# Masked graph attention with layer norm: the copies that finish the transpose are shared out anew, and the adjacency loads move to another queue

## The edit

The 16 copies of a chunk are dealt out anew: GpSimd 7, ScalarE 2 (new), DMA 7, VectorE none. In the first chunk and the last four (`HELPED`) they are GpSimd 6, ScalarE 3, DMA 5, VectorE 2. The adjacency loads past the first seven leave ScalarE's queue for SyncE's, directly behind the chunk's own moves, each in two halves with a semaphore each. At the start the values are loaded per chunk with a semaphore for each, and the sixth and seventh adjacency chunks are asked for ahead of three quarters of the values. VectorE's `norm` of a pair comes two units later.

```diff
-    BY_POOL = ((0, 0), (1, 1), (2, 2), (3, 3), (0, 1), (1, 2), (2, 3), (3, 0))
-    BY_DVE = ((1, 0), (3, 2))
-    BY_DMA = ((0, 2), (2, 0), (1, 3), (3, 1), (0, 3), (2, 1))
-    MOVES = 16 * len(BY_DMA)
     SCALE = 1.0 / TEMPERATURE
     assert GROUPS * UNITS == STEPS and ALL_GROUPS == ALL_STEPS
+
+
+    POOL_MOVES = ((0, 0), (1, 1), (2, 2), (3, 3), (0, 1), (1, 2), (2, 3))
+    ACT_MOVES = ((1, 0), (3, 2))
+    DMA_MOVES = ((0, 2), (2, 0), (1, 3), (3, 1), (0, 3), (2, 1), (3, 0))
+    HELPED = [k for k in range(ALL_CHUNKS) if k == 0 or k >= ALL_CHUNKS - CHUNKS]
+
+    def by_pool(k):
+        return POOL_MOVES[:6] if k in HELPED else POOL_MOVES
+
+    def by_act(k):
+        return ACT_MOVES + DMA_MOVES[6:] if k in HELPED else ACT_MOVES
+
+    def by_dve(k):
+        return POOL_MOVES[6:] + DMA_MOVES[5:6] if k in HELPED else ()
+
+    def by_dma(k):
+        return DMA_MOVES[:5] if k in HELPED else DMA_MOVES
+
+    def moves_landed(k):
+        return 16 * sum(len(by_dma(j)) for j in range(k % TURNED, k + 1, TURNED))
 
     with ExitStack() as ctx:
 
@@ -103,8 +119,9 @@
 
         weight_landed = sem("weight_landed")
         inputs_landed = [sem(f"inputs_landed{c}") for c in range(CHUNKS)]
-        values_landed = sem("values_landed")
-        adj_landed = [sem(f"adj_landed{s}") for s in range(SLOTS)]
+        values_landed = [sem(f"values_landed{i}") for i in range(CHUNKS)]
+        first_adj_landed = [sem(f"first_adj_landed{s}") for s in range(SLOTS)]
+        adj_landed = [[sem(f"adj_landed{s}_{t}") for t in range(2)] for s in range(SLOTS)]
         moved = [sem(f"moved{s}") for s in range(TURNED)]
         xt_landed = [sem(f"xt_landed{i}") for i in range(2)]
         x_landed = [sem(f"x_landed{i}") for i in range(2)]
@@ -123,6 +140,7 @@
         exp_done = sem("exp_done")
         blocks_turned = sem("blocks_turned")
         pool_moved = sem("pool_moved")
+        act_moved = sem("act_moved")
         dve_moved = sem("dve_moved")
         steps_summed = sem("steps_summed")
         sum_copied = sem("sum_copied")
@@ -168,21 +186,31 @@
             def load_x(p):
                 sp.dma_start(x_sb[:, p % 2, :, :], rows_of(x, p)).then_inc(x_landed[p % 2], 16)
 
+            def load_first_adj(k):
+                sp.dma_start(ring[:, k, :, :], adj_chunk(k)).then_inc(first_adj_landed[k], 16)
+
             def load_adj(k):
-                sp.dma_start(ring[:, k, :, :], adj_chunk(k)).then_inc(adj_landed[k], 16)
-
-            def load_values():
+                j = k - SLOTS
+                sp.wait_ge(moved[j % TURNED], moves_landed(j))
+                sp.wait_ge(act_moved, j + 1)
+                sp.wait_ge(pool_moved, j + 1)
+                if j in HELPED:
+                    sp.wait_ge(dve_moved, HELPED.index(j) + 1)
+                for t in range(2):
+                    sp.dma_start(ring[:, k % SLOTS, t, :],
+                                 adj_chunk(k)[:, t, :]).then_inc(adj_landed[k % SLOTS][t], 16)
+
+            def load_values(i):
                 by_part = values.rearrange("(i c b l) n -> c l i b n", c=4, b=BLOCKS, l=Q)
                 for c in range(4):
-                    for i in range(CHUNKS):
-                        sp.dma_start(values_sb[c * Q : (c + 1) * Q, i, :, :],
-                                     by_part[c][:, i, :, :]).then_inc(values_landed, 16)
+                    sp.dma_start(values_sb[c * Q : (c + 1) * Q, i, :, :],
+                                 by_part[c][:, i, :, :]).then_inc(values_landed[i], 16)
 
             def move(k):
                 sp.wait_ge(blocks_turned, 2 * k + 2)
                 if k >= TURNED:
                     sp.wait_ge(steps_summed, CHUNK_STEPS * (k - TURNED + 1))
-                for a, c in BY_DMA:
+                for a, c in by_dma(k):
                     sp.dma_start(turned(k, a, c), quadrant(k, a, c)).then_inc(moved[k % TURNED], 16)
 
             def store(p):
@@ -192,26 +220,30 @@
             sp.dma_start(weight_sb[:, :], weight_t).then_inc(weight_landed, 16)
             load_inputs(0)
             load_xt(0)
-            load_adj(0)
+            load_first_adj(0)
             load_inputs(1)
-            load_adj(1)
+            load_first_adj(1)
             load_inputs(2)
             load_inputs(3)
+            load_first_adj(2)
+            load_first_adj(3)
             load_xt(1)
-            load_adj(2)
-            load_adj(3)
-            load_adj(4)
-            load_values()
+            load_values(0)
+            load_first_adj(4)
+            for k in (SLOTS - 2, SLOTS - 1):
+                sp.wait_ge(keys_made, KEYS // 2 * (k - SLOTS + 3))
+                load_first_adj(k)
+            for i in range(1, CHUNKS):
+                load_values(i)
             load_x(0)
             load_x(1)
             sp.wait_ge(query_ready, 1)
             load_xt(2)
-            for k in (SLOTS - 2, SLOTS - 1):
-                sp.wait_ge(keys_made, KEYS // 2 * (k - SLOTS + 3))
-                load_adj(k)
             for k in range(ALL_CHUNKS):
                 p, c = divmod(k, CHUNKS)
                 move(k)
+                if k + SLOTS < ALL_CHUNKS:
+                    load_adj(k + SLOTS)
                 if c == 0 and p >= 2:
                     store(p - 2)
                 if c == 1 and p >= 2:
@@ -262,9 +294,13 @@
                 if q == 0 and p >= 2:
                     pe.wait_ge(y_ready, p - 1)
                 if j == 0:
-                    pe.wait_ge(moved[k % TURNED], MOVES * (k // TURNED + 1))
+                    pe.wait_ge(moved[k % TURNED], moves_landed(k))
                     pe.wait_ge(pool_moved, k + 1)
-                    pe.wait_ge(dve_moved, k + 1)
+                    pe.wait_ge(act_moved, k + 1)
+                    if k < CHUNKS:
+                        pe.wait_ge(values_landed[k], 16 * 4)
+                    if k in HELPED:
+                        pe.wait_ge(dve_moved, HELPED.index(k) + 1)
                 for b in (2 * j, 2 * j + 1):
                     probs = cols_of[:, k % TURNED, :, :, b * Q : (b + 1) * Q].rearrange("p t a m -> p (t a) m")
                     last = pe.matmul(sum_ps[p % 2][:, 0, :], values_sb[:, k % CHUNKS, b, :], probs,
@@ -289,7 +325,6 @@
                             make_keys(h)
             pe.wait_ge(consts_ready, 2)
             pe.wait_ge(keys_ready, KEYS)
-            pe.wait_ge(values_landed, 16 * 4 * CHUNKS)
             for s in range(ALL_STEPS):
                 if s + LEAD < ALL_GROUPS:
                     scores(s + LEAD)
@@ -309,8 +344,10 @@
 
             def mask(g):
                 k = g // 2
-                if g % 2 == 0:
-                    act.wait_ge(adj_landed[k % SLOTS], 16 * (k // SLOTS + 1))
+                if k < SLOTS:
+                    act.wait_ge(first_adj_landed[k], 16)
+                else:
+                    act.wait_ge(adj_landed[k % SLOTS][g % 2], 16 * (k // SLOTS))
                 nc.scalar.activation(unit(g), ring[:, k % SLOTS, g % 2, :], ACT.Relu,
                                      bias=BIG, scale=-BIG).then_inc(mask_ready, 1)
 
@@ -322,11 +359,13 @@
                                      scale=SCALE,
                                      accum_out=unit_sum[:, p % 3, t, c : c + 1]).then_inc(exp_done, 1)
 
-            def load_adj(k):
-                act.wait_ge(moved[(k - SLOTS) % TURNED], MOVES * ((k - SLOTS) // TURNED + 1))
-                act.wait_ge(pool_moved, k - SLOTS + 1)
-                act.wait_ge(dve_moved, k - SLOTS + 1)
-                nc.scalar.dma_start(ring[:, k % SLOTS, :, :], adj_chunk(k)).then_inc(adj_landed[k % SLOTS], 16)
+            def move(k):
+                act.wait_ge(blocks_turned, 2 * k + 2)
+                if k >= TURNED:
+                    act.wait_ge(steps_summed, CHUNK_STEPS * (k - TURNED + 1))
+                for a, c in by_act(k):
+                    last = nc.scalar.activation(turned(k, a, c), quadrant(k, a, c), ACT.Copy)
+                last.then_inc(act_moved, 1)
 
             for h in range(3):
                 keys_high(h)
@@ -337,11 +376,11 @@
                         keys_high(h)
             for g in range(ALL_UNITS):
                 exp(g)
-                k = (g - 5) // 2
-                if g % 2 and 0 <= k < ALL_CHUNKS - SLOTS:
-                    load_adj(k + SLOTS)
                 if g + MASK_LEAD < ALL_UNITS:
                     mask(g + MASK_LEAD)
+                if g % 2 == 0 and g:
+                    move(g // 2 - 1)
+            move(ALL_CHUNKS - 1)
 
         @block.vector
         def _(dve):
@@ -377,7 +416,7 @@
                 dve.wait_ge(blocks_turned, 2 * k + 2)
                 if k >= TURNED:
                     dve.wait_ge(steps_summed, CHUNK_STEPS * (k - TURNED + 1))
-                for a, c in BY_DVE:
+                for a, c in by_dve(k):
                     last = nc.vector.tensor_copy(turned(k, a, c), quadrant(k, a, c))
                 last.then_inc(dve_moved, 1)
 
@@ -445,15 +484,16 @@
                 if p >= 0 and u == 0:
```

(7 more changed lines are left out.)

## The computation

```python
# x: 6144 x 128 f32, adj: 6144 x 6144 int32 (0/1), inp: 6144 x 128, weight: 128 x 128
anchor_adj = einsum('md,de,ne->mn', x, weight, inp)
scores = where(adj > 0, anchor_adj, NEG_PAD)
atten = softmax(scores / 0.07, axis=1)
y = x + atten @ inp
out = (y - mean(y)) / sqrt(var(y) + 1e-5)        # over the 128 columns
```

## Baseline

| what | value |
|---|---|
| time, median of 3 runs | 1003.47 us |
| the profiled execution: its own time, and its span | 1002.42 us, 1000.6 us |
| TensorE matmul busy | 939.9 us (94%) |
| VectorE busy | 887.8 us (89%) |
| GpSimd busy | 739.6 us (74%) |
| ScalarE busy | 584.3 us (58%) |
| matmul busy from 200 to 400 us | 195.06 us, granted clock 1.00 |
| matmul busy from 50 to 75 us | 18.34 us, granted clock 0.76 |
| matmul busy from 975 to 1001 us | 12.91 us, granted clock 0.80 |
| mean share of the 16 DMA engines, 200 to 400 us | 0.77 |
| ScalarE waits for adjacency, 200 to 800 us | 220.5 us in 61 waits |

### One profiled run, no edit

The page is one execution under the profiler, slowest core; times in us unless marked ns, Lnnn a source line. Parts: engine busy times, 40 slices in busy tenths (PEclk is TensorE's granted clock), DMA queues, the critical chain, the costliest instruction groups (busy, mean ns, idle before and its releaser), DMA issues. The chain is left out here.

```text
span 1000.6 us, 12380 instructions
## 1 busy us (share of the span) xinstructions
PE 939.9 (94%) x4104; PEld 769.3 (77%) x4104; DVE 887.8 (89%) x1092; ACT 584.3 (58%) x589; POOL 739.6 (74%) x872
## 2 busy tenths in 40 slices
PE   7779999999999999999999999999999999999875
PEld 4568877877887878788888778787887787787764
DVE  4789898898998988998989989989989899899862
ACT  4575665656565656566565656565666656565620
POOL 1157787687877877877878778778778787787793
PEclk9979999999999999999999999999999999999987
DMA  9977777787877877877878778778778677786431
GB/s 363 265 260 215 236 223 226 212 261 213 247 227 228 240 215 234 232 236 208 261 214 246 229 226 246 211 237 227 241 207 265 209 242 233 222 250 204 131 87 34
DMA packets 95887, 224.24 MB, mean 224 GB/s; under 512 B 12240, under 2 KB 70736, under 8 KB 95824
## 3 DMA queue, kind: packets, MB, share of 16 engines
q10 hardware_dynamic: 24208, 139.99, 43.4%
q1 hardware_dynamic: 71616, 83.47, 30.9%
HBM read 163.64 MB, written 3.15 MB: 167 GB/s over the span
## 5 line engine op out<-in xcount | busy, mean ns | idle before, releaser
L488 POOL COPY cols_of<-ring 32x768 f32<-32x768 f32 x768 | 690.3, 899 | 219.2 <-DVE ring L374 181.9
L270 PE MATMUL sum_ps<-cols_of,values_sb 128*128 128x256 f32 x2304 | 594.1, 383 | 29.0 <-POOL cols_of L488 12.9
L270 PEld LDWEIGHTS sum_ps<-cols_of,values_sb 128*128 128x128 f32 x2304 | 434.4, 190 | 124.6 <-DMA cols_of<-ring 24.6
L314 ACT ACTIVATE ring<-ring 128x1536 f32<-128x1536 int32 x192 | 283.5, 1478 | 334.1 <-DMA ring<-adj_dram 334.1
L359 DVE CUSTOM_DVE_ANT_0 ring<-score_ps,ring 128x1536 f32<-128x1536 f32 x192 | 334.9, 1744 | 18.2 <-ACT ring L314 8.1
L253 PE MATMUL score_ps<-keys_hi,query_hi 128*128 128x512 f32 x576 | 326.6, 567 | 19.7 <-DVE unit_max L359 19.7
L374 DVE STREAM_TRANSPOSE ring<-ring 128x1536 f32<-128x1536 f32 x192 | 340.1, 1772 | 0.1
L321 ACT ACTIVATE ring<-ring,exp_bias 128x1536 f32<-128x1536 f32 x192 | 300.2, 1564 | 23.8 <-DVE exp_bias L369 23.6
L255 PE MATMUL score_ps<-keys_hi,query_lo 128*128 128x512 f32 x576 | 228.2, 396 | 0.0
L254 PE MATMUL score_ps<-keys_lo,query_hi 128*128 128x512 f32 x576 | 226.7, 394 | 0.0
L381 DVE COPY cols_of<-ring 32x768 f32<-32x768 f32 x192 | 158.5, 825 | 4.6
(11 more groups left out here) (22 smaller groups left out, 98.5 us busy)
## 6 DMA issues: line engine op xcount, KB each, us to landing
ring<-adj_dram ACTq DMA_DIRECT2D x89, 1536.0 KB, 8.0
cols_of<-ring SPq DMA_DIRECT2D x576, 96.0 KB, 5.8
ring<-adj_dram SPq DMA_DIRECT2D x7, 1536.0 KB, 13.4
ring<-inputs_t_dram SPq DMA_DIRECT2D x4, 768.0 KB, 11.9
xt_sb<-x_t_dram SPq DMA_DIRECT2D x24, 128.0 KB, 4.3
values_sb<-values_dram SPq DMA_DIRECT2D x16, 192.0 KB, 7.5
x_sb<-x_dram SPq DMA_DIRECT2D x24, 128.0 KB, 6.0
out_dram<-out_sb SPq DMA_DIRECT2D x24, 128.0 KB, 4.9
```

The costliest lines, as they stand in the source:

```text
L270: last = pe.matmul(sum_ps[p % 2][:, 0, :], values_sb[:, k % CHUNKS, b, :], probs, start=q == 0 and b == 0, stop=q == STEPS - 1 and b == BL ...
L314: nc.scalar.activation(unit(g), ring[:, k % SLOTS, g % 2, :], ACT.Relu, bias=BIG, scale=-BIG).then_inc(mask_ready, 1)
L488: last = nc.gpsimd.tensor_copy(turned(k, a, c), quadrant(k, a, c))
```

## A guess before measuring

The prediction took TensorE to bound the steady state, with VectorE close behind. From 1003.5 us it took 18 (middle), 7 (end) and 6 (start), giving 972 us, expected between 955 and 991.

## On the chip

Run time went up by 4.9%.

The changed kernel takes 1051.94 us (median of 4 runs, 1050.71 to 1053.73) against 1003.24 us for the kernel before: a ratio of 1.0486, 95% interval 1.0466 to 1.0505. It is slower by 4.9%. The profiled execution took 1050.71 us, with a span of 1048.9 us.

A forecast was written before the change was run, and what follows sets the result against it.

The forecast's parts named there:

- VectorE running ahead: Steady state: VectorE loses about 2.2 us a chunk, runs ahead of TensorE and transposes earlier, so copies land before the sums.
- the middle: Steady-state chunks: a gap of some 0.34 us a chunk, near 30 us over 88 chunks, of which 18 us counted back.
- The other side: SyncE, waiting before the next chunk's moves, lets them land late: 0.3 us more a chunk, about 1019 us; chance 0.10 slower.
- the 9.5 us that TensorE needs: TensorE's chunk in steady state: 9.36 us for its steps, about 9.5 us with the pair's small products.
- moves and loads that collide: DMA engines in the middle: share goes from 0.77 to about 0.85, so 18 of the 30 us are counted.
- the end: Last four chunks: six GpSimd copies replace eight, 4 x 1.8 = 7.2 us, of which 7 counted.
- the start: Before the steady state: adjacency asked for earlier gives 6 us back, the clock included.
- the wait for masked scores: Start: TensorE waits 10.88 us behind adjacency asked for after all the values; asking earlier was counted as 6 us back.
- ScalarE's copies: Each chunk: two copies of an estimated 0.85 us go into time in which ScalarE waits for adjacency.

## Looking back

### Why the prediction was wrong

**The main cause.** The adjacency load was put on SyncE, between one chunk's moves and the next chunk's, and it may start only when the moves that SyncE has just issued have landed. SyncE issued one thing after the other in the order of the program, so the next moves waited for that landing too, and the queue went in a closed round: about 4.1 us to issue six moves, about 5.1 us from the issue of the seventh until it has landed, 0.8 us to issue two half loads, and on most chunks 0.4 us for some other transfer. That is some 10.5 us, and TensorE, which needs 1.56 us for each of a chunk's six steps, waited for it on nearly every chunk (55 waits before the sums in the 56.6 chunks between 200 and 800 us, 41 of them put down to moves by DMA; 51.6 us in all): from the first sum to the last score product the changed kernel took 65.6 us longer than the kernel before. When the load alone was moved behind the next chunk's moves, with all copies and bytes the same, the kernel took 964.14 us instead of 1051.94. With the loads back on ScalarE's queue it took 974.9 us.

**The step that failed.** From VectorE running ahead, the prediction concluded that the copies land before the sums ask for them, and that 18 us come back in the middle. That takes a chunk's moves to be issued when its blocks are transposed. In the changed kernel they were issued when SyncE came round: it waited 5.1 us in 600 for transposed blocks and 251.9 us for its own moves. The middle, from the first sum to the last score product, lost 65.6 us in place of returning 18.

**The other side was named, and priced wrong.** The prediction told that SyncE might hold the next moves back, at 0.3 us a chunk and 1019 us in all, with a chance of 0.10. The direction was right there and the price was not: the middle grew by 0.74 us a chunk, from 9.79 to 10.53. The round could have been added up before the result. The page of the kernel before gave a median of 5.8 us for a move from issue to landing, and SyncE's timeline there shows 3.84 to 4.75 us for six issues (start, duration; then KB each, median us to landing):

```profile
609.74 3.84 SPq L186 DMA_DIRECT2D cols_of<-ring  x6
...
cols_of<-ring SPq DMA_DIRECT2D x576, 96.0 KB, 5.8
```

By these rows, six issues and the landing of the seventh come to an estimated 9.6 to 10.6 us before the load is even issued, against the 9.5 us that TensorE needs. The prediction weighed the load by the share of the DMA engines, and did not sum the queue of the engine that issues it.

**The DMA engines were not short on average.** The prediction counted a loss for moves and loads that collide at a DMA share of 0.85. The changed kernel ran at 0.76 between 200 and 400 us, and once a chunk the engines stood empty for about a microsecond. With the load behind the next chunk's moves the share was 0.78 there, at a faster pace, and TensorE did not wait in the 20 us read; with the loads on ScalarE's queue it was 0.84, near the 0.85, and the kernel still took only 974.9 us. The collision has a part in the round all the same: the next moves were issued directly behind the load and took a median of 5.5 us to land, where they took 2.2 in the kernel with the load moved back. With 2.2 us in place of 5.1 the round would come to an estimated 7.5 us, less than TensorE's 9.5. By this estimate the loss needs both, a slow landing and a queue that waits for it: with the loads on ScalarE's queue the landing took 6.3 us, but SyncE did not wait for it. That a closed round with short landings costs nothing was not tested.

The runs agree with a rule of the Trainium skill, "DMA: Bandwidth & Descriptors", section "Rules for kernel authors": issue a transfer early and wait on its semaphore late. In the changed kernel the wait stood directly behind the issue (1051.94 us), and one chunk later it was over before SyncE came to it (964.14 us). The same page, section "Issuing engines are not separate DMA queues", says that starting DMAs from several engines saves only the sequencer's time to start them, usually small beside the DMA itself. The runs agree in so far as a second queue was not needed: one queue in the better order took 964.14 us, two queues 974.9. But in the order of the changed kernel one queue took 1051.94, so the queue of the loads mattered by more than the time to start them: what a queue spends is its issues (seven moves took 4.55 to 4.93 us in four rounds, of some 10.5) and every wait that stands in front of the next issue.

**What was right.** Once the load is out of the way, the rest of the change comes out near the forecast: 964.14 us, where the prediction said 972. That the sums lie so close is in part luck, since the terms were off both ways. By the trace of the kernel with the load behind the next moves, the middle returned 23.3 us (forecast 18), the end 13.9 (forecast 7) and the start 1.6 (forecast 6). The middle came to 9.54 us a chunk between 200 and 800 us, the 9.5 that was worked out beforehand. The end was mis-sized because only the GpSimd copies saved in the last four chunks were counted (4 x 1.8 us): TensorE's idle time before the sums there, 15.7 us, fell to 3.4 in the changed kernel, and GpSimd's copies no longer ended any of it. How the surplus divides was not tested. At the start the wait for masked scores fell from 10.88 to 2.83 us as hoped, and a wait of 6.37 us for the first moves took most of its place. That is the same oversight on the same queue: SyncE issued the first chunk's moves at 51.72 us instead of 45.23, after twelve loads of values, although the blocks had been ready since about 45 us. ScalarE's copies took 0.841 us each, estimated at 0.85; with them in place TensorE waited 0.5 us before the sums in 600 us of the kernel that took 964.14.

### What to carry to other kernels

A queue that issues transfers in order is an engine with a period of its own: add up its issues and every wait that stands between them for one round, and compare the sum with the period of the engine that sets the pace. A wait for the landing of what the same queue has just issued puts the full landing time into that sum; placed behind the next round's issues, the same wait no longer showed here (964.14 against 1051.94 us). A transfer moved from a queue of its own to one that others share is judged by what then waits behind it, and not by its bytes alone.

### What the runs showed of the hardware

A move's landing depends on the load that is under way beside it. In the kernel whose loads stand behind the next chunk's moves (964.14 us), the DMA issues from 200 to 800 us are (KB each, median us from issue to landing):

```profile
ring<-adj_dram SPq DMA_DIRECT2D x125, 768.0 KB, 5.8
cols_of<-ring SPq DMA_DIRECT2D x439, 96.0 KB, 2.2
```

The same 96 KB move takes 2.2 us there, where SyncE mostly waits some microseconds for the next blocks between the load and the moves (211.2 us in 63 waits). It takes 5.5 us in the changed kernel, where it is issued directly behind two half loads on the same queue, and 6.3 us in the kernel whose loads come on ScalarE's queue. In one round of that kernel the two moves issued ahead of the load (at 419.7 and 420.3 us) landed in 2.2 and 2.3 us, and the five issued behind it in 5.1 to 7.3. So the greater part of the landing time in the closed round (the difference from 5.5 to 2.2 us) goes with the load ahead of the moves, whichever queue it is on. The Trainium skill, "DMA: Bandwidth & Descriptors", section "Queues, rings and completion order", says that each DMA engine consumes the descriptors of one queue in their order. The 5.5 us on one queue agree with that; the 6.3 us with two queues show that the order within a queue is not the whole of it.

GpSimd's and VectorE's copies take longer beside each other. GpSimd's mean copy is 0.90 us in both kernels where VectorE copies too (901 and 903 ns between 200 and 800 us) and 0.82 us in the four where it does not there; in the kernel before, VectorE's own copies range from 547 to 1094 ns. In one chunk of that kernel, at 618.9 us, the first two GpSimd copies, made while VectorE copied, took 1.20 and 1.07 us, and one made after it 0.82 us. VectorE's `norm`, two units later in the changed kernel, took 304 to 864 ns between 200 and 800 us where all 30 before took 339 to 348; in the one pair looked at (418.9 us) it ran beside GpSimd's copies, which stayed at 0.82 us. That GpSimd is the cause there was not isolated, and what any of this was worth was not tested.
